# Input norm spread over other steps of a software-pipelined dilated attention block

### What does this kernel compute?

```python
def attn(h):                     # 16 heads of 64, S = 512
    q, k, v = h @ w_q, h @ w_k, h @ w_v
    local = seg[None, :] == seg[:, None]                    # segments of 64
    dil = (diff > 0) & (diff % 4 == 0) & (diff <= 4 * 64)   # every fourth row
    mask = where(local | dil, 0.0, -inf)
    return softmax(q @ k.T * 64 ** -0.5 + mask) @ v @ w_o

def ffn(h):
    w = up_aux @ (lora_up @ (lora_down @ down_aux))
    return h @ W.T + b + h @ w.T

x = x + layernorm(attn(layernorm(x)))
x = x + layernorm(ffn(layernorm(x)))
```

### What was edited?

The lags of all stages of the heads grow by three, and the input's steps are placed anew: statistics at step 0 of a batch, norm at step 3 (before: 2), class copies at step 4 (3), transpose at step 7 (4), which leaves the transpose one step ahead of the first projection, as it was, and takes statistics and norm from two steps apart to three. Against the heads of the batch before, which share those steps, statistics and norm come three and two steps earlier. The tail's middle statistics go from the start of one step to the end of the step before. In the input's turning step TensorE projects its second head between the class scores and the local scores, ScalarE writes `xC_hi` right behind `xT_hi`, and in a tail step ScalarE splits the local part of p ahead of the y copies. GpSimd's `add_odd` waits, in the steps that have a norm, until VectorE has finished it, and in one step until `xv_hi` is written.

```diff
@@ -42,11 +42,11 @@
 PAIR = 2 * GROUPS
 
 
-LAG_Y, LAG_S, LAG_SHIFT, LAG_PV = 5, 6, 7, 9
-LAG_TAIL = 10
+LAG_XV, LAG_Y, LAG_S, LAG_SHIFT, LAG_PV = 8, 8, 9, 10, 12
+LAG_TAIL = 13
 LAST_LAG = LAG_TAIL + 6
 
-G_LOAD, G_STATS, G_NORM, G_CLASS, G_XT, G_XV = 0, 0, 2, 3, 4, 5
+G_LOAD, G_STATS, G_NORM, G_CLASS, G_XT = 0, 0, 3, 4, 7
 
 
 class Pos:
@@ -448,13 +448,27 @@
                 p = Pos(i, s, LAG_SHIFT + 1)
                 if p.valid(TOTAL):
                     split_p(p)
+                px, pt = Pos(i, s, 0), [Pos(i, s, LAG_TAIL + n) for n in range(7)]
                 p = Pos(i, s, LAG_PV)
-                if p.g > 0 and p.valid(TOTAL) and PAIR * i + s < END:
-                    add_odd(p)
+                if p.valid(TOTAL) and PAIR * i + s < END:
+                    if px.g == G_NORM and px.valid(TOTAL):
+                        wait_batch(pool, xn_ready, px, 1, 1)
+                    if pt[1].g == GROUPS - 1 and pt[1].valid(TOTAL):
+                        wait_batch(pool, a_ln_ready, pt[1], 1, 1)
+                    if pt[3].g == GROUPS - 1 and pt[3].valid(TOTAL) and PAIR * i + s != END - 1:
+                        wait_batch(pool, hid_ready, pt[3], 1, 1)
+                    if pt[6].g == GROUPS - 1 and pt[6].valid(TOTAL):
+                        wait_batch(pool, f_ln_ready, pt[6], 1, 1)
+                    px = Pos(i, s, LAG_XV)
+                    if px.g == 0 and px.valid(TOTAL):
+                        wait_batch(pool, xv_hi_ready, px, 1, 1)
+                    if p.g > 0:
+                        add_odd(p)
                 p = Pos(i, s, 0)
                 if p.g == G_STATS and p.valid(TOTAL):
                     rsqrt(x_var, x_rstd, x_mv, x_stats_ready, x_var_ready, x_rstd_ready, p)
-                if p.g == G_XV and p.valid(TOTAL):
+                p = Pos(i, s, LAG_XV)
+                if p.g == 0 and p.valid(TOTAL):
 
                     wait_batch(pool, z_done, p, GROUPS, -GROUPS)
                     wait_batch(pool, xv_hi_ready, p, 1, 1)
@@ -540,6 +554,8 @@
 
             def scores_middle(p):
                 class_scores(p, xC_lo, y_hi, True)
+
+            def scores_local(p):
                 local_scores(p, xT_hi, y_hi, True, False)
 
             def scores_end(p):
@@ -636,6 +652,11 @@
                     project(py, 0)
                 if ps.valid(TOTAL):
                     scores_middle(ps)
+                if new and py.valid(TOTAL):
+                    bank_free(py, prev, 1)
+                    project(py, 1)
+                if ps.valid(TOTAL):
+                    scores_local(ps)
                 if tail:
 
                     wait_batch(pe, hidT_ready, pf, 1, 1)
@@ -644,7 +665,7 @@
                     last.then_inc(ffn_done, 1)
                 if ps.valid(TOTAL):
                     scores_end(ps)
-                if py.valid(TOTAL):
+                if py.valid(TOTAL) and not new:
                     bank_free(py, prev, 1)
                     project(py, 1)
                 if new:
@@ -794,6 +815,12 @@
 
         @block.scalar
         def _(act):
+            def split_local(ph):
+
+                wait_step(act, exp_ready, ph, 1, 1)
+                wait_step(act, z_done, ph, 1, -3)
+                act.activation(p_hi[ph.s % 4][:, CLS:SC], p32[ph.s % 2][:, CLS:SC], ACT.Copy).then_inc(p_hi_ready, 1)
+
             def scale_odd(pv):
 
                 u = work[1][:].rearrange("q (r d) -> q r d", r=DIL)
@@ -828,6 +855,8 @@
                     wait_batch(act, xT_done, p, 1, 1)
                     wait_batch(act, shifted, p, GROUPS, -GROUPS)
                     act.activation(xT_hi[p.par][:], work[0][:], ACT.Copy).then_inc(xT_hi_ready, 1)
+                    wait_batch(act, xT_hi_ready, p, 1, 1)
+                    act.activation(xC_hi[p.par][:], xT_hi[p.par][:].rearrange("d (j r) -> d r j", r=DIL), ACT.Copy).then_inc(xC_ready, 1)
                 pf = Pos(i, s, LAG_TAIL + 5)
                 turned_first = p.g == G_XT and p.valid(TOTAL) or pf.g == GROUPS - 1 and pf.valid(TOTAL)
                 if pf.g == GROUPS - 1 and pf.valid(TOTAL):
@@ -835,6 +864,9 @@
                     wait_batch(act, hidT_done, pf, 1, 1)
                     act.activation(hidT[:], work[0][:], ACT.Copy).then_inc(hidT_ready, 1)
 
+                pf_tail = pf.g == GROUPS - 1 and pf.valid(TOTAL)
+                if pf_tail and ph.valid(TOTAL):
+                    split_local(ph)
                 for n in range(HG):
                     if py.valid(TOTAL):
 
@@ -842,11 +874,8 @@
                         wait_step(act, y_done, py, HG, n + 1)
                         wait_step(act, y_lo_ready, py, 1, -1)
                         act.activation(y_sb[py.s % 2][:, h, :], work[h][:], ACT.Copy).then_inc(y_copied, 1)
-                    if n == 0 and ph.valid(TOTAL):
-
-                        wait_step(act, exp_ready, ph, 1, 1)
-                        wait_step(act, z_done, ph, 1, -3)
-                        act.activation(p_hi[ph.s % 4][:, CLS:SC], p32[ph.s % 2][:, CLS:SC], ACT.Copy).then_inc(p_hi_ready, 1)
+                    if n == 0 and ph.valid(TOTAL) and not pf_tail:
+                        split_local(ph)
                 if py.valid(TOTAL):
 
                     wait_step(act, y_copied, py, HG, HG)
@@ -860,10 +889,6 @@
                     for r in range(DIL):
                         last = act.activation(hid[:, r, :], x_mid[:, r, :], ACT.Identity, bias=t_off[:, r:r + 1], scale=t_rstd[1][:, r:r + 1])
                     last.then_inc(hid_ready, 1)
-                if p.g == G_XT and p.valid(TOTAL):
-
-                    wait_batch(act, xT_hi_ready, p, 1, 1)
-                    act.activation(xC_hi[p.par][:], xT_hi[p.par][:].rearrange("d (j r) -> d r j", r=DIL), ACT.Copy).then_inc(xC_ready, 1)
                 if pv.valid(TOTAL):
                     for h in range(HG):
 
@@ -1016,11 +1041,6 @@
                     dve.tensor_tensor(xT_lo[p.par][:], work[0][:], xT_hi[p.par][:], ALU.subtract).then_inc(xT_lo_ready, 1)
                 pt = [Pos(i, s, LAG_TAIL + n) for n in range(7)]
                 tail = [q.g == GROUPS - 1 and q.valid(TOTAL) for q in pt]
-                pm = Pos(i, s, LAG_TAIL + 3)
-                if pm.g == GROUPS - 1 and pm.valid(TOTAL):
-
-                    wait_batch(dve, x_mid_ready, pm, 1, 1)
-                    norm_stats(DIL, x_mid, t_stats[1], t_mv[1], stat_step[1], stats_ready[1], pm)
                 if tail[5]:
                     wait_batch(dve, ffn_done, pt[5], 1, 1)
                     dve.tensor_tensor(ffn[:], work[0][:].rearrange("q (r d) -> q r d", r=DIL), bias[:].unsqueeze(1).to_broadcast([P, DIL, D]), ALU.add).then_inc(ffn_ready, 1)
@@ -1036,6 +1056,13 @@
                     shifts(ps)
                     add_even(pv)
 
+                p = Pos(i, s, LAG_XV)
+                if p.g == 0 and p.valid(TOTAL):
+
+                    wait_batch(dve, xn_class_ready, p, 16 * NP, 16 * NP)
+                    wait_batch(dve, z_done, p, GROUPS, -GROUPS)
+                    dve.tensor_copy(xv_hi[p.par][:], xn[:]).then_inc(xv_hi_ready, 1)
+                p = Pos(i, s, 0)
                 if p.g == G_STATS and p.valid(TOTAL):
                     wait(dve, x_loaded[p.par], p, 16, 16)
 
@@ -1051,12 +1078,6 @@
                         last = dve.tensor_scalar(xn[:, DIL + t, 1:D], x_in[p.par][:, t, 1:D], x_mv[:, t, 0:1], x_rstd[:, t:t + 1],
                                                  ALU.subtract, ALU.mult)
                     last.then_inc(xn_ready, 1)
-                if p.g == G_XV and p.valid(TOTAL):
-
-                    wait_batch(dve, xn_class_ready, p, 16 * NP, 16 * NP)
-                    wait_batch(dve, z_done, p, GROUPS, -GROUPS)
-                    dve.tensor_copy(xv_hi[p.par][:], xn[:]).then_inc(xv_hi_ready, 1)
-
                 if tail[0]:
 
                     wait_batch(dve, att_ready, pt[0], 1, 1)
@@ -1065,6 +1086,10 @@
                     norm_stats(DIL, att[pt[0].par], t_stats[0], t_mv[0], stat_step[0], stats_ready[0], pt[0])
                 if tail[1]:
                     norm_apply(a_ln, att[pt[1].par], 0, a_ln_ready, pt[1])
+                if tail[2]:
+
+                    wait_batch(dve, x_mid_ready, pt[2], 1, 1)
+                    norm_stats(DIL, x_mid, t_stats[1], t_mv[1], stat_step[1], stats_ready[1], pt[2])
                 if tail[3] and PAIR * i + s == END - 1:
 
                     wait_batch(dve, rstd_ready[1], pt[3], 1, 1)
```

### What did one profiled run look like?

The page is one execution under the profiler, slowest core; times in us unless marked ns, Lnnn a source line. Parts: engine busy times, 40 slices in busy tenths (PEclk is TensorE's granted clock), DMA queues, the critical chain, the costliest instruction groups (busy, mean ns, idle before and its releaser), DMA issues.

```text
span 653.7 us, 21660 instructions
## 1 busy us (share of the span) xinstructions
PE 594.9 (91%) x8677; PEld 451.1 (69%) x8677; DVE 540.8 (83%) x1608; ACT 486.6 (74%) x809; POOL 489.2 (75%) x291
## 2 busy tenths in 40 slices
PE   2776999999999999999999999999999999999871
PEld 1643777777777767777777767777777767777761
DVE  1448797789889989899989988899989988989766
ACT  1145888888878887888878887887878887888840
POOL 3024768888789877898789887898789787889742
PEclk9778999999999999999999999999999999999995
DMA  5000000001001000010001000010001000000000
GB/s 169 1 0 18 3 18 2 13 9 34 3 3 35 18 19 3 2 43 26 3 2 35 19 18 4 2 50 19 2 3 35 19 18 3 15 22 3 18 19 16
DMA packets 16392, 12.15 MB, mean 19 GB/s; under 512 B 4287, under 2 KB 13988, under 8 KB 16292
## 3 DMA queue, kind: packets, MB, share of 16 engines
q1 hardware_dynamic: 15824, 10.62, 5.6%
q10 hardware_dynamic: 468, 0.15, 0.1%
HBM read 6.44 MB, written 2.10 MB: 13 GB/s over the span
## 4 chain that ended last, share of the span: by engine, by line
PE 71%; DVE 12%; issue 7%; ACT 6%; DMA 1%; POOL 1%; ACTq 0%; DVEq 0%; POOLq 0%
PE work L593 16%; PE score L520 11%; PE work L567 10%; PE score L527 8%; PE work L584 7%; PE work L513 4%; PE score L537 4%; PE work L515 4%; PE work L514 3%; DVE blk_max L981 2%; ACT y_sb L844 2%; DVE turned L976 2%; DMA ua_sb<-in_L_ffn_up_aux_dram 1%; ACT p_hi L856 1%; DVE att L968 1%
## 5 line engine op out<-in xcount | busy, mean ns | idle before, releaser
L432 POOL TENSOR_TENSOR p_lo<-p,p_hi 128x1536 f16<-128x1536 f32 x63 | 195.7, 3107 | 2.8 <-ACT p_hi L814 2.7
L446 POOL TENSOR_TENSOR y_lo<-y_sb,y_hi 128x1024 f16<-128x1024 f32 x64 | 136.6, 2135 | 72.4 <-ACT y_hi L854 72.3
L593 PE MATMUL work<-vo,z_sb 128*128 128x128 f32 x992 | 127.1, 282 | 2.9 <-ACT z_sb L872 2.9
L844 ACT ACTIVATE y_sb<-work 128x512 f32<-128x512 f32 x128 | 76.3, 596 | 68.7 <-PE work L515 66.0
L976 DVE STREAM_TRANSPOSE turned<-score 128x1536 f32<-128x1536 f32 x64 | 113.0, 1766 | 14.7 <-PE score L527 14.3
L593 PEld LDWEIGHTS work<-vo,z_sb 128*128 128x128 f32 x992 | 115.4, 192 | 9.0 <-ACT z_sb L872 4.0
L981 DVE TENSOR_REDUCE blk_max<-turned 128x48 f32<-128x1536 f32 x64 | 112.2, 1753 | 2.2
L877 ACT ACTIVATE p<-score,g_max 128x1536 f32<-128x1536 f32 x63 | 97.1, 1542 | 0.0
L806 ACT ACTIVATE u_sb<-work,rden 128x128 f32<-128x128 f32 x216 | 61.5, 367 | 33.8 <-DVE rden L964 33.8
L426 POOL TENSOR_TENSOR att_odd<-att_odd,u_sb 128x512 f32<-128x512 f32 x54 | 72.9, 1350 | 8.1 <-ACT u_sb L806 8.1
L854 ACT ACTIVATE y_hi<-y_sb 128x1024 f16<-128x1024 f32 x64 | 67.7, 1057 | 2.0
(11 more groups left out here) (196 smaller groups left out, 1149.8 us busy)
## 6 DMA issues: line engine op xcount, KB each, us to landing
x_in<-_attn_hidden_states_dram SPq DMA_DIRECT2D x8, 256.0 KB, 3.1
xn<-xn SPq DMA_DIRECT2D x32, 64.0 KB, 2.2
x_res<-_attn_hidden_states_dram SPq DMA_DIRECT2D x8, 256.0 KB, 2.8
out_dram<-x_out SPq DMA_DIRECT2D x7, 256.0 KB, 2.1
y_lo<-shift SPq DMA_DIRECT2D x64, 2.0 KB, 1.7
wq_sb<-in_L_attn_w_q_dram SPq DMA_DIRECT2D x1, 512.0 KB, 3.9
wk_sb<-in_L_attn_w_k_dram SPq DMA_DIRECT2D x1, 512.0 KB, 6.2
wv_sb<-in_L_attn_w_v_dram SPq DMA_DIRECT2D x1, 512.0 KB, 7.5
```

The lines of the kernel that those rows point to most:

```text
L432: pool.tensor_tensor(p_lo[p.s % 4][:], p32[p.s % 2][:], p_hi[p.s % 4][:], ALU.subtract).then_inc(p_ready, 1)
L446: pool.tensor_tensor(y_lo[p.s % 4][:].rearrange("d h g r i -> d (h g r i)"), y_sb[p.s % 2][:].rearrange("d h n -> d (h n)"), y_hi[p.s % 4] ...
L593: last = pe.matmul(to[h][:, r * P:(r + 1) * P], z_sb[p.s % 2][h][:, r * P:(r + 1) * P], vo[:, h * PAIRS_W + p.g, :], start=True, stop=True)
L844: act.activation(y_sb[py.s % 2][:, h, :], work[h][:], ACT.Copy).then_inc(y_copied, 1)
```

### How long did it take before?

| what | before |
| --- | --- |
| median of three runs | 656.71 us |
| profiled execution, its own time | 655.46 us |
| its span | 653.7 us |
| mean granted TensorE clock | 0.971 |
| TensorE busy | 594.9 us, 91% |
| TensorE weight loads | 451.1 us, 69% |
| VectorE busy | 540.8 us, 83% |
| ScalarE busy | 486.6 us, 74% |
| GpSimd busy | 489.2 us, 75% |
| TensorE's share of the chain that ended last | 71% |
| VectorE's share of it | 12% |
| GpSimd's idle time before y_lo (64 times) | 72.4 us |

### What was expected?

TensorE was taken to bound the steady part. Waits of 5.0 and 2.9 us, 7.9 in all, plus some 1 us for small gaps, minus little, took 656.7 - 9 to 648.0 us, range 642.0 to 654.5.

### Faster or slower?

Faster: a run takes 1.3% less time than it did.

| | before | after |
| --- | --- | --- |
| median of eight runs each | 658.02 us | 650.54 us |
| lowest and highest | 654.11, 661.49 us | 645.18, 652.08 us |
| profiled execution, its own time | 655.46 us | 651.74 us |
| its span | 653.7 us | 650.0 us |
| mean granted TensorE clock | 0.971 | 0.963 |

The ratio of the times is 0.9866, with a 95% interval of 0.9834 to 0.9897: the changed kernel is 1.3% faster, some 8.8 us. The two medians themselves lie 7.5 us apart.

A forecast was written before the change was run, and what follows sets the result against it.

The forecast's parts named there:

- TensorE bounds the steady part: Steady part: TensorE busy for 91% of the span; other engines matter only where their lateness reaches it.
- The wait of the transposes for att: Input's turning step: two norms overflow VectorE's step before; own step for input's norm removes nearly all of 5.0 us.
- xC_hi behind xT_hi ends the wait for z_sb: Input's turning step: moving xC_hi earlier stops it delaying z_sb copies; output matmuls' wait, 2.9 us over seven times.
- Sum: 7.9 us of waits: TensorE's waits in the turning step: 5.0 us for att plus 2.9 us for z_sb, expected to go.
- small gaps: Gaps of weight loads in the same turning step, expected to give some 1 us more.
- minus little: Deduction from the summed gain, given no size of its own.
- The second head between the scores helps ScalarE: Turning step: head 1 projected before local scores, with early xC_hi, should stop xC_hi delaying z_sb copies; no separate size.
- The strongest other side: Gated steps: holding att_odd exhausts GpSimd's slack before y_lo, adding 22 us, about 670 us; slower by over 1%: 0.06.

### Why the prediction held in its time and not in its first cause

The change made the kernel 1.3% faster (658.02 to 650.54 us, ratio 0.9866, 0.9834 to 0.9897), and 648 us with 642.0 to 654.5 had been forecast. The main cause is that GpSimd's addition of the odd heads now waits until VectorE has done a step's norm. With these waits alone, in the kernel before, the time fell to a ratio of 0.9902 (0.9873 to 0.993), the turning step, in which the input is transposed, from 10.98 to 10.03 us, and the 49 steps that were measured in every kernel by 5.8 of the 8.8 us that the whole change gives. With everything of the change but these waits the ratio was 0.9998 (0.9971 to 1.0024), though those 49 steps kept 3.2 us. The second cause is that ScalarE writes xC_hi early: alone, it took 2.8 us off them.

Point by point:

- *TensorE bounds the steady part, and only its waits can be won.* Held. Both kernels run steps of 8.59 us but for two in each batch, and six turning steps, from 10.98 to 9.64 us each but one, make 7.9 of the 8.8 us. (That TensorE "has no gap" in whole slices is more than the page says: its digit 9 is a busy share of 90% or more.) The rest is 0.16 us in each tail step, the one in which `hid` is transposed. Which edit gives it was not tried by itself: the tail steps are 10.50 to 10.54 us in all kernels with the new places, which also split p earlier in them, and 10.64 to 10.71 in all with the old ones.
- *The wait of the transposes for att comes from two norms in one step, and a step of its own for the input's norm removes it, while the gate helps.* This step failed, in what it named as the remedy. With the gate (the waits ahead of GpSimd's addition) and both norms still in one step, the wait was gone altogether: the norms took 2.11 us together instead of 3.1. With the new places and no gate, the turning step did lose its wait (9.69 us), but the norm, alone in its step, ran beside two of GpSimd's additions and took 3.00 us, and the projection of the next step waited 0.83 us for att; that step went from 8.59 to 9.60 us. The prediction set about 7 us of VectorE's fixed work and the norms against 9.2 us a step, and took the norm at 2.04 us wherever it stands; in its new place it took 3.00. The 9.2 us is the mean over a batch, where an ordinary step has 8.59. Even so two gated norms (7 + 2.11 us) made no wait for att, nor did one of 2.03 us beside a single addition, while 3.00 and 3.1 us of norms did. So VectorE could run over an ordinary step by some 0.5 us without harm (an estimate from these figures), and the limit lies between 2.1 and 3.0 us of norms.
- *xC_hi behind xT_hi ends the wait for z_sb.* Held. Moved alone, it took the turning step from 10.98 to 10.48 us and left the wait for att untouched; forecast were 2.9 us in all, and the 49 steps lost 2.8.
- *Sum: 7.9 us of waits plus 1 for small gaps, "minus little".* The total of 9 was near, in part by luck, since the "little" was mis-sized and so were the small gaps. x_mid's statistics had been counted as a relief of the turning step; placed in front of xT_lo they made TensorE wait for xT_lo, 3.2 us over six times. With the statistics behind xT_lo again the turning step was 9.06 us instead of 9.64 and the 49 steps 3.1 us less (one run, 647.06 us). By the distances of the same instructions in the traces before and after, a turning step won 1.00 us ahead of the transposes, 0.48 ahead of the output matmuls and 0.09 in small gaps behind the start of the attention, and lost 0.22 between the transposes and the attention. So the small gaps gave some 0.5 us in six batches, not 1, and the tail steps, which the sum leaves out, gave 1.0.
- *The second head between the scores helps ScalarE.* It did nothing in the changed kernel: with it late again the turning step took 9.63 us, the same. While TensorE waits for xT_lo in either order, moving work ahead of that wait only lengthens it. Whether it helps once that wait is gone stays open: with x_mid's statistics behind xT_lo and the second head early, the attention starts 3.71 us into the turning step; with the old places, the gate, the early xC_hi and the second head late, 4.11 us.
- *The strongest other side: GpSimd's slack is used up, some 670 us.* It didn't come. The gate made GpSimd idle some 28 us before its additions, waiting for norms and the xv copy, and its idle time before y_lo only went from 72.4 to 68.1 us. With the gate alone it stood 2.04 us before an addition in each of six batches, and no engine waited for that addition. The estimate had missed that GpSimd waited for these norms before the change as well, right behind its addition: 10.9 us before x_mid, which needs a_ln, and 4.1 us before the output, which needs f_ln. Both are 0.0 in the changed kernel, so that half of the 28 us is an old wait in a new place:

```profile
L470 POOL TENSOR_TENSOR x_mid<-a_ln,x_res 128x512 f32<-128x512 f32 x7 | 8.9, 1275 | 10.9 <-DVE a_ln L948 10.9
...
L484 POOL TENSOR_TENSOR x_mid<-a_ln,x_res 128x512 f32<-128x512 f32 x7 | 8.9, 1277 | 0.0
```

The first line is of the kernel before, the second of the changed one.

The gate and the early xC_hi alone, with all places as before, took 648.74 us (ratio 0.9819, 0.9767 to 0.9871) and 438.9 us for the 49 steps, against 439.0 for the whole change. The rest of the change is together worth nothing measurable beside them, but it is a gain and a loss that cancel: x_mid's statistics in their new place cost 3.1 us over the 49 steps, and the lags, the other places and the reordered work of TensorE and ScalarE give about as much. Which of these gives what was not tried.

Why a norm is longer beside an addition shows in its four instructions. In the kernel with new places and no gate, the norm that met two additions of GpSimd took 0.32, 1.30, 0.33 and 1.29 us. The additions ran from 212.45 to 213.79 and from 213.93 to 215.25 us, and the two long instructions ended at 213.87 and 215.34, some 0.09 us behind one addition each. Had the two engines merely shared a bandwidth, all four instructions would have been stretched, and not two of them fourfold. The longest of all, 2.27 us, ended at 70.70, 0.08 us behind a subtraction of GpSimd (p_lo, 67.52 to 70.62). This kernel has 32 such instructions of over 1 us in its norms: each started while GpSimd was at a two-input operation and ended 0.08 to 0.09 us behind that operation's end. The kernel before has 20 of them, which all end so too, the changed kernel has one, near the start, and the kernel with the gate alone none. The Trainium skill, page "SBUF — State Buffer", section "Who interferes with whom", says that VectorE and GpSimd have a pair of ports in common, and that, when VectorE is in a mode that takes both its port pairs, whichever instruction is issued first has the common pair for its whole length and the other is fully blocked. By the same section `tensor_scalar` is among the operations that can be in such a mode. The trace agrees with such a block, by the ends above and by a median of 0.34 us beside a maximum of 2.27. No run here shows the mode of an instruction or the ports, so that the ports are the reason rests on the skill.

### What carries over to other kernels?

Where two engines block each other, order them before you spread their work: one wait that puts the slack engine's instruction behind the tight engine's short ones can give what a new schedule can't, and a new place without it may meet a worse neighbour. An operation's duration belongs to the place where it was measured: the norm took 1.09, 2.04 or 3.00 us, depending on whether it met none, one or two of GpSimd's additions. So before moving it, count what it will meet there. And when an operation is moved out of a crowded step, look at what it now precedes on its own engine: 1.3 us of statistics ahead of a subtraction (xT_lo) that TensorE waits for gave back 0.5 us per batch.

### What did the runs show of the hardware?

- The tensor_scalar instructions of 128x128 float32 of the norms took 0.56 us (hid) and 0.53 (f_ln) in the mean beside GpSimd's additions, and 0.32 both when these were held back. The mean hides what happens: of the four of a norm one took 1.3 us and three 0.3. GpSimd's own addition went from 1.35 to 1.28 us. The gate costs GpSimd waits, and not work: both engines' busy sums fell, VectorE's from 540.8 to 526.3 us and GpSimd's from 489.2 to 485.9.
- At the start, TensorE's lower clock lasted 20.5 to 34.1 us in the eight profiled executions, in two or three stretches, and the time of one kernel varied by 1%, in part with it. From 90 us to the last mask matmul the granted clock was full in all of them, and step lengths agreed to 0.02 us between batches, or nearly, but for single steps (9.84 once in six, beside 9.63). So differences of a few tenths of a percent can be read from the steps of one profile where medians of eight runs can't tell them. It takes both, though: steps from the middle don't show what the start costs (3.2 us less in 49 steps, and a ratio of 0.9998).
